# Adding the row maxima to the turned attention scores: selection matmuls in place of a transfer into the stacks

## The edit

The maxima's parts are laid out in 128 columns (48 used, the others zero), transposed and copied whole into MT, which now has 128 rows. Each head has a selection tile PICK, 128 rows by 128 columns, with ones in the three rows that hold this head's parts. After the four stack matmuls of a quarter, four matmuls with PICK as the stationary side and MT as the moving side add the maxima into the same bank. The transfer of MT and its semaphores are gone, the key side of the stacks is cleared to zero in place of ones, and the stack matmuls of both directions use all 128 rows. VectorE builds PICK ahead of its first statistics.

```diff
-                if nxt and nxt.att:
-
-                    wait(sp, *all_to("mT_ready", nxt.n))
-                    sp.dma_start(QKS[MAX_AT:128, nxt.turn % STACKS, :, 0, :], MT[:, nxt.n % 2, :])\
-                      .then_inc(sem[f"m_stacked{nxt.turn % STACKS}"], 16)
...
+            nc.vector.memset(MPARTS[:, :, :].rearrange("s p c -> s (p c)").bitcast(F32), 0.0).then_inc(sem["m_cleared"], 1)
+            nc.vector.tensor_reduce(PICK1[:, :], tile("ident")[:, 0:MROWS * H].rearrange("p (m h) -> p h m", m=MROWS),
+                                    AX.X, ALU.add).then_inc(sem["pick_steps"], 1)
+            dve.wait_ge(sem["pick_steps"], 1)
+            nc.vector.tensor_copy(PICK[:, :, :], PICK1[:, :].unsqueeze(2).to_broadcast([128, H, 128])).then_inc(sem["pick_steps"], 1)
...
             def copy_maxima(it):
                 wait(dve, *all_to("mT_psum", it.n))
-                if it.n >= 2 and ITEMS[it.n - 2].att:
-                    wait(dve, *m_stacked(ITEMS[it.n - 2]))
-                nc.vector.tensor_copy(MT[:, it.n % 2, :], M_BANK[0:MROWS * H, 0:S // 2].bitcast(BF16)).then_inc(sem["mT_ready"], 1)
+                wait(dve, *all_to("st_psum", it.n - 2))
+                nc.vector.tensor_copy(MT[:, it.n % 2, :], M_BANK[:, 0:S // 2].bitcast(BF16)).then_inc(sem["mT_ready"], 1)
...
             def turned_scores(it, u):
 
-                if u == 0:
-                    wait(pe, *m_stacked(it))
                 wait(pe, *at("exp_done", it.n, u - 1))
                 bank = T_BANK[u % 2]
                 if it.masked:
                     mask(it, bank, True)
                 for i in range(4):
+
                     h = 4 * i + u
-                    last = nc.tensor.matmul(bank[0:it.keys, i * S:(i + 1) * S], stack_of(it, h, 1, 128, it.keys),
-                                            stack_of(it, h, 0, 128, S), start=not it.masked, stop=True, skip_group_check=True)
+                    nc.tensor.matmul(bank[0:it.keys, i * S:(i + 1) * S], stack_of(it, h, 1, it.keys),
+                                     stack_of(it, h, 0, S), start=not it.masked and i == 0, stop=False, skip_group_check=True)
+                if u == 0:
+                    wait(pe, *all_to("mT_ready", it.n))
+                for i in range(4):
+                    last = nc.tensor.matmul(bank[0:it.keys, i * S:(i + 1) * S], PICK[:, 4 * i + u, 0:it.keys],
+                                            MT[:, it.n % 2, :], start=False, stop=True, skip_group_check=True)
                 last.then_inc(sem["st_psum"], 1)
```

More of the change, by code:

```diff
@@ L31 @@
 MROWS = 3
-MAX_AT = 128 - MROWS
-ONE_ONE = 1 + 0x3F80 * 2.0 ** -23
 STACKS = 4
@@ L136 @@
         "c_eps", "c_rstd", "c_normed", "c_psum", "cn_psum", "c_ready", "cn_ready", "mask_steps", "mask_psum", "mask_relu",
-        "mask_neg", "mask_exp", "stored")
+        "mask_neg", "mask_exp", "stored", "m_cleared", "pick_steps")
 def count(name, n, more=0):
@@ L198, in xattn_kernel @@
         MRES = sb("MRES", [S, 2, H])
-        MPARTS = sb("MPARTS", [S, 2, MROWS, H], BF16)
-        MT = sb("MT", [MROWS * H, 2, S], BF16)
+        MPARTS = sb("MPARTS", [S, 2, 128], BF16)
+        MT = sb("MT", [128, 2, S], BF16)
+        PICK1 = sb("PICK1", [128, H])
+        PICK = sb("PICK", [128, H, 128], BF16)
         PT = sb("PT", [128, 2, H, S])
@@ L231, in xattn_kernel @@
                for name in [*RISES, *ONCE, *(f"w_loaded{i}" for i in range(len(LOADS))),
-                            *(f"stacked{i}" for i in range(STACKS)), *(f"m_stacked{i}" for i in range(STACKS)), *(f"stack_cleared{i}" for i in range(STACKS))]}
+                            *(f"stacked{i}" for i in range(STACKS)), *(f"stack_cleared{i}" for i in range(STACKS))]}
         def at(name, n, more=0):
@@ L243, in stacked @@
             return sem[f"stacked{it.turn % STACKS}"], 16 * len(PRODUCTS) * (it.turn // STACKS + 1)
-        def m_stacked(it):
-            return sem[f"m_stacked{it.turn % STACKS}"], 16 * (it.turn // STACKS + 1)
         def x_done(n):
@@ L263, in clear_stack @@
             for rows in (slice(32, 64), slice(64, 128)):
-                for which, value in ((0, 0.0), (1, ONE_ONE)):
-                    engine.memset(QKS[rows, i, :, which, :].bitcast(F32), value).then_inc(sem[f"stack_cleared{i}"], 1)
+                for which in (0, 1):
+                    engine.memset(QKS[rows, i, :, which, :].bitcast(F32), 0.0).then_inc(sem[f"stack_cleared{i}"], 1)
         def col(name, k=0):
@@ L439, in _ @@
             nc.vector.tensor_copy(IDENT_B[:, :], tile("ident")).then_inc(sem["consts_copied"], 1)
+            nc.vector.memset(MPARTS[:, :, :].rearrange("s p c -> s (p c)").bitcast(F32), 0.0).then_inc(sem["m_cleared"], 1)
[3 more added lines that the diff above has]
+            nc.vector.tensor_copy(PICK[:, :, :], PICK1[:, :].unsqueeze(2).to_broadcast([128, H, 128])).then_inc(sem["pick_steps"], 1)
+            dve.wait_ge(sem["m_cleared"], 1)
             dve.wait_ge(sem["consts_set"], 8)
@@ L483, in split_maxima, with part @@
                 p = it.n % 2
+                def part(j):
+                    return MPARTS[:, p, j * H:(j + 1) * H]
                 if k == 0:
@@ L486, in split_maxima @@
                     wait(dve, *all_to("mT_psum", it.n - 2))
-                    nc.vector.tensor_copy(MPARTS[:, p, 0, :], NEGM[:, p, :]).then_inc(sem["m_split"], 1)
+                    nc.vector.tensor_copy(part(0), NEGM[:, p, :]).then_inc(sem["m_split"], 1)
                 elif k == 1:
                     wait(dve, *at("m_split", it.n, 1))
-                    nc.vector.tensor_tensor(MRES[:, p, :], NEGM[:, p, :], MPARTS[:, p, 0, :], ALU.subtract).then_inc(sem["m_split"], 1)
+                    nc.vector.tensor_tensor(MRES[:, p, :], NEGM[:, p, :], part(0), ALU.subtract).then_inc(sem["m_split"], 1)
                 elif k == 2:
                     wait(dve, *at("m_split", it.n, 2))
-                    nc.vector.tensor_copy(MPARTS[:, p, 1, :], MRES[:, p, :]).then_inc(sem["m_split"], 1)
+                    nc.vector.tensor_copy(part(1), MRES[:, p, :]).then_inc(sem["m_split"], 1)
                 else:
                     wait(dve, *at("m_split", it.n, 3))
-                    nc.vector.tensor_tensor(MPARTS[:, p, 2, :], MRES[:, p, :], MPARTS[:, p, 1, :], ALU.subtract)\
-                      .then_inc(sem["m_parts"], 1)
+                    nc.vector.tensor_tensor(part(2), MRES[:, p, :], part(1), ALU.subtract).then_inc(sem["m_parts"], 1)
             def copy_maxima(it):
                 wait(dve, *all_to("mT_psum", it.n))
-                if it.n >= 2 and ITEMS[it.n - 2].att:
-                    wait(dve, *m_stacked(ITEMS[it.n - 2]))
-                nc.vector.tensor_copy(MT[:, it.n % 2, :], M_BANK[0:MROWS * H, 0:S // 2].bitcast(BF16)).then_inc(sem["mT_ready"], 1)
+                wait(dve, *all_to("st_psum", it.n - 2))
+                nc.vector.tensor_copy(MT[:, it.n % 2, :], M_BANK[:, 0:S // 2].bitcast(BF16)).then_inc(sem["mT_ready"], 1)
             def row_max(it, u):
@@ L954, in mask, with stack_of @@
                                  MASK[:, m, :].unsqueeze(1).to_broadcast([S, 4, S]), start=True, stop=False, skip_group_check=True)
-            def stack_of(it, h, which, depth, width):
-                return QKS[0:depth, it.turn % STACKS, h, which, 0:width]
+            def stack_of(it, h, which, width):
+                return QKS[:, it.turn % STACKS, h, which, 0:width]
             def scores(it, u):
@@ L971, in scores @@
                     h = 4 * i + u
-                    last = nc.tensor.matmul(bank[:, i * it.keys:(i + 1) * it.keys], stack_of(it, h, 0, MAX_AT, S),
-                                            stack_of(it, h, 1, MAX_AT, it.keys), start=not it.masked, stop=True, skip_group_check=True)
+                    last = nc.tensor.matmul(bank[:, i * it.keys:(i + 1) * it.keys], stack_of(it, h, 0, S),
+                                            stack_of(it, h, 1, it.keys), start=not it.masked, stop=True, skip_group_check=True)
                 last.then_inc(sem["s_psum"], 1)
             def turned_scores(it, u):
-                if u == 0:
-                    wait(pe, *m_stacked(it))
                 wait(pe, *at("exp_done", it.n, u - 1))
@@ L995, in turn_maxima @@
                 wait(pe, *all_to("y_read", it.n - (2 if kind_is(item(it.n - 2), "moe") else 3)))
-                nc.tensor.transpose(M_BANK[0:MROWS * H, 0:S // 2].bitcast(BF16),
-                                    MPARTS[:, it.n % 2, :, :].rearrange("p m h -> p (m h)"), IDENT_B[:, :]).then_inc(sem["mT_psum"], 1)
+                nc.tensor.transpose(M_BANK[:, 0:S // 2].bitcast(BF16),
+                                    MPARTS[:, it.n % 2, :], IDENT_B[:, :]).then_inc(sem["mT_psum"], 1)
             def sums(it, r):
@@ L1119, in _ @@
                     pe.wait_ge(sem["consts_copied"], 3)
+                    pe.wait_ge(sem["pick_steps"], 2)
                 if n == -SLOTS + 2:
```

## The program it belongs to

```python
q = (x @ Wq).reshape(B, S, H, 8)
k = (ctx @ Wk).reshape(B, T, H, 8)
v = (ctx @ Wv).reshape(B, T, H, 8)
scores = jnp.einsum('bqhd,bkhd->bhqk', q, k) * SCALE
attn = jax.nn.softmax(scores, axis=-1)
out = jnp.einsum('bhqk,bkhd->bqhd', attn, v).reshape(B, S, 128) @ proj_w + proj_b
x = x + out
```

## Where the time went without the edit

| what | value |
|---|---|
| median of 3 runs | 516.66 us (512.78 to 516.74) |
| profiled execution, span of its slowest core | 510.8 us |
| PE busy / weight loads busy | 383.2 us (75%) / 309.4 us (61%) |
| DVE / ACT / POOL busy | 280.7 / 206.2 / 101.2 us |
| mean granted TensorE clock of that core | 0.913 |
| transfers into stacks | 216 of products (64 KB), 36 of maxima (12 KB) |

### Its profile

How to read it: one execution, slowest core, us unless ns; L and a number is a source line. 1 busy time by engine, 2 the same in 40 slices (tenths; PEclk the granted TensorE clock), 3 DMA queues, 4 the chain that set the end, 5 groups by cost and what they waited for, 6 DMA issues and landing times.

```text
span 510.8 us, 13011 instructions; the slowest of 8 cores (494.7 to 510.8 us)
## 1 busy us (share of the span) xinstructions
PE 383.2 (75%) x4828; PEld 309.4 (61%) x4828; DVE 280.7 (55%) x929; ACT 206.2 (40%) x519; POOL 101.2 (20%) x175
## 2 busy tenths in 40 slices
PE   1459776777686878878999999885678548977686
PEld 0337555556574656657998898554556426655566
DVE  6556665654566776774422434764754235666442
ACT  1214343353343453445555566242333403342244
POOL 7321133211211232110000110122311201132110
PEclk9999888899978996899999999998988866997779
DMA  5675664550656332200000220515320353453300
GB/s 143 88 117 106 124 97 99 102 196 15 82 95 53 47 59 40 35 4 2 1 2 5 29 31 13 54 24 45 37 31 2 27 37 34 49 46 39 33 2 21
DMA packets 59060, 26.35 MB, mean 52 GB/s; under 512 B 50215, under 2 KB 56488, under 8 KB 58920
## 3 DMA queue, kind: packets, MB, share of 16 engines
q1 hardware_dynamic: 59000, 25.54, 34.2%
HBM read 10.02 MB, written 0.26 MB: 20 GB/s over the span
## 4 chain that ended last, share of the span: by engine, by line
issue 78%; POOL 16%; PE 2%; DMA 2%; ACT 1%; SPq 0%; POOLq 0%; DVE 0%; ACTq 0%
POOL PARTS L426 5%; POOL RSTD L402 4%; POOL XB L418 4%; POOL PT L421 3%; DMA ROW<-rows 2%; PE OB L1040 1%; PE T L1027 1%; POOL GATE L413 1%; ACT PT L840 0%; PE OB L1007 0%; PE MB L1017 0%; ACT L840 0%; POOLq L417 0%; POOL CRSTD L406 0%; POOLq L147 0%
## 5 line engine op out<-in xcount | busy, mean ns | idle before, releaser
L792 ACT ACTIVATE PT<-T 77x512 f32<-77x512 f32 (+1 forms) x144 | 81.1, 592 | 111.9 <-PE T L986 110.0
L508 DVE TENSOR_REDUCE NEGM<-S 128x4 f32<-128x308 f32 (+1 forms) x144 | 83.0, 595 | 26.9 <-PE S L972 25.6
L972 PE MATMUL S<-QKS 125*128 125x128 bf16 (+1 forms) x576 | 54.3, 232 | 37.4 <-DMA QKS<-PARTS 35.4
L972 PEld LDWEIGHTS S<-QKS 125*128 125x128 bf16 x576 | 40.6, 112 | 54.9 <-DMA QKS<-PARTS 39.4
L402 POOL TENSOR_TENSOR RSTD<-VE,NHALF 128x1 f32<-128x1 f32 x55 | 30.1, 548 | 210.9 <-DVE VE L456 210.9
L986 PE MATMUL T<-QKS 128*128 128x128 bf16 (+1 forms) x576 | 57.6, 236 | 8.7 <-DMA QKS<-MT 5.3
L426 POOL TENSOR_TENSOR PARTS<-QK,PARTS 128x256 bf16<-128x256 f32 x36 | 24.1, 669 | 184.6 <-ACT PARTS L827 184.6
L515 DVE RECIPROCAL REC<-OB 128x128 f32<-128x128 f32 x36 | 34.5, 957 | 40.4 <-PE OB L1007 40.3
L799 ACT ACTIVATE XT<-A,COL 128x128 f32<-128x128 f32 x55 | 25.2, 458 | 74.2 <-PE A L917 74.1
L986 PEld LDWEIGHTS T<-QKS 128*128 128x128 bf16 (+1 forms) x576 | 42.9, 117 | 19.0 <-ACT PT L792 6.4
L917 PE MATMUL A<-TILE,XN 128*128 128x128 f32 x55 | 19.9, 361 | 42.9 <-DVE XN L462 39.8
(11 more groups left out here) (125 smaller groups left out, 550.0 us busy)
## 6 DMA issues: line engine op xcount, KB each, us to landing
QKS<-PARTS SPq DMA_DIRECT2D x216, 64.0 KB
W<-weights SPq DMA_DIRECT2D x14, 512.0 KB, 4.9
ROW<-rows SPq DMA_DIRECT2D x1, 896.0 KB, 8.6
W<-weights SPq DMA_DIRECT2D x3, 256.0 KB, 6.5
QKS<-QKS SPq DMA_DIRECT2D x1, 640.0 KB, 8.2
QKS<-MT SPq DMA_DIRECT2D x36, 12.0 KB
X<-x SPq DMA_DIRECT2D x1, 320.0 KB, 3.6
TILE<-tiles SPq DMA_DIRECT2D x1, 320.0 KB, 4.6
```

Source lines behind the costliest of these rows:

```text
L508: nc.vector.tensor_reduce(NEGM[:, it.n % 2, u:H:4], S_BANK[u % 2][:, 0:4 * it.keys].rearrange("p (h k) -> p h k", h=4), AX.X, ALU.max, neg ...
L792: nc.scalar.activation(PT[0:it.keys, it.n % 2, 4 * u:4 * u + 4, :].rearrange("p h s -> p (h s)"), T_BANK[u % 2][0:it.keys, :], ACT.Exp, sc ...
L972: last = nc.tensor.matmul(bank[:, i * it.keys:(i + 1) * it.keys], stack_of(it, h, 0, MAX_AT, S), stack_of(it, h, 1, MAX_AT, it.keys), star ...
```

## Measured

The kernel now needs 2.9% less time.

The changed kernel takes 497.71 us (496.27 to 498.54, 4 runs) beside 516.18 us for the kernel before (512.78 to 516.74, 4 runs). The ratio is 0.9705, with a 95% interval of 0.9648 to 0.9763: some 15 us faster, where 523 us and slower was forecast.

What follows compares the result with a forecast made beforehand. No engine was taken as saturated; in attention steps TensorE works in fixed order with brief stops. Terms 14 + 2 - 5 - 2 = +9 us, less some 3 us for the clock, gave 523 us, range 512 to 534 us.

Steps and rivals of the forecast that it cites:

- the start: Before the first statistics VectorE builds the selection tiles, about 1.8 us; counted as 2 us, part hidden by later transfers.
- The forecast's own way to a faster kernel: Selections 5 us on the path, earlier products save 10, lost wait 6, start 2: 508 us; faster by over 1%: 0.13.
- about 0.4 us per attention item: Attention steps on TensorE: 576 selection matmuls take 30 us, of which 36 x 0.4 = 14 us lengthen the path.
- 3 us for the clock: Whole kernel: some 3 us less if the busier TensorE keeps its clock up more of the time.
- lost wait for the maxima's transfer: TensorE waited for the maxima's transfer only 8.8 us in four places; 5 us expected back.
- held product transfers, issued earlier: Transfer queue, freed of 84.7 us waiting for copied maxima, issues held last products about 1.5 us earlier: 2 us more saved.

## Looking back

### Why the prediction was wrong

The forecast was 523 us, slower; measured was a ratio of 0.9705, some 501 us on the same footing. The main cause of the gain is that a transfer was taken off the way from the row maxima to the turned scores, together with the transfer queue's and TensorE's waits for it, and that the matmuls which replace it (the selections, which add the maxima to the scores in the same bank) cost nothing on the path. The changed kernel has a ratio of 0.9705 to the kernel before; with the queue's wait, the 12 KB transfer and TensorE's wait for its landing all put back, and the selections kept, it is 0.9945. That is 2.4 points, 12 us of the 15 us (+/- 1.0 point, the intervals in quadrature). The remaining 0.5 points, 3 us, agree with what 576 matmuls added to the kernel before gave by themselves, 0.9947 (0.9905 to 0.999), though 0.9945 with its interval of 0.9866 to 1.0024 can't be told from 1. The forecast summed to 6 us slower and 15 us faster was measured; the steps below account for these 21 us: some 14 us on the selections and the clock together, 5 us on the lost transfer and the queue, 2 us on the start. The forecast's own way to a faster kernel ended at 508 us, still 7 us above what was measured, as it too kept a cost for the selections (5 us) and gave the clock nothing.

Point by point:

- **The forecast put about 0.4 us per attention item, 14 us in all, on the path for the selections. This step failed, and it was the largest.** Their size was right: 0.22 us for four at full clock, where 0.21 us was taken. But the sum went by durations at a fixed clock. 576 matmuls of the same kind added alone to the kernel before gave a ratio of 0.9947 (0.9905 to 0.999), 3 us faster and not 14 us slower. Two things paid for their 30 us, in about equal parts: TensorE was busy only 14.4 us longer (397.6 against 383.2 us), with the clock at 0.936 and 0.947 on the two dies and shorter f32 matmuls, and its time without a matmul fell by 18.9 us (from 127.6 to 108.7 us). The forecast let 16 of the 30 us fall into gaps and kept 14 us on the path; what it left out of that term was the clock. In the kernel before, TensorE spent some 87 us of the 505 us at 1.2 GHz (mean granted clock 0.914). From 376 to 440 us the clock was 0.79 with TensorE busy 44.3 of the 64 us; from 255 to 300 us it was 1.00 with 42.7 of the 45 us busy. With the selections 51 us are at the lower level (0.948). An estimate of what that gives back: 36 us fewer at half speed, with TensorE busy 75% of the time, 36 x 0.75 / 2 = 13.5 us of TensorE time. The Trainium skill, page "TensorE: Matmul & The Clock Gate", part 1, says of the clock gate that "the default state is throttled, and activity releases the throttle"; the clocks of these runs agree, 0.914 without the added matmuls and 0.936 to 0.967 with them.
- **The sum took only 3 us for the clock.** The effect was named but undersized, by the estimate above. Ten matmuls that compute nothing ahead of each of 55 transposes, which overwrite them, raised the clock from 0.914 to 0.950 and gave a ratio of 0.9926 (0.987 to 0.9982). That gain isn't firm, as the median of all ten executions was that of the kernel before (514.57 and 514.5 us); it is firm that they cost nothing.
- **The free first dose isn't a rule for more.** Doing each selection twice (with half weights, so that the sums stay) cost 2.3 points, 12 us. The clock rose once more, to 0.956 and 0.967 on the two dies, but TensorE was busy 23.8 us longer than in the changed kernel and stood only 15.1 us less. A likely reason, argued from durations and not isolated: a quarter of 8 matmuls passes in 0.45 us, within the 0.592 us of ScalarE's exponential that it runs beside, while 12 would take about 0.67 us and set the pace themselves. ScalarE's waits for the turned scores agree: 125.2 us, against 105.9 us with each selection done once.
- **The lost wait for the maxima's transfer was credited with 5 us.** The mechanism was right, the size too small. With the queue's wait and the transfer in both kernels, TensorE's wait for its landing alone moved the ratio from 0.9791 to 0.9945, 8 us (1.5 +/- 1.2 points), although the list of waits names the transfer for only 3.1 us in 3 places with the wait (the interval of the 8 us is 2 to 14 us and so includes 3.1 us). The forecast took 5 of "8.8 us in four places", which was a misreading: that figure adds the weight loads' waits to those of the matmuls. TensorE's matmuls waited for this transfer 5.3 us in two places and 2.2 us in two others, ahead of the masks, 7.5 us in all. It is likely that a late start of the turned scores comes back further on, as later projections and later product transfers; that chain was not followed through.
- **The held product transfers, issued earlier, were to give 2 us more.** Whether they do can't be told: with the queue's old wait put back alone the kernel stayed at 0.973 (0.9641 to 0.982), against 0.9705, and with the transfer back in the queue too, though TensorE didn't wait for it, it was 0.9791. Each step is within its uncertainty. The products themselves did come earlier, and TensorE's waits for them fell from 39.1 to 27.0 us in the median over the cores. With the queue's wait back they were 33.4 us and with the transfer too 36.0 us, while the time hardly moved: fewer waits for a transfer aren't yet time won.
- **The start was counted at 2 us.** TensorE's first matmul came 1.5 us later (12.13 against 10.64 us), as counted, but the first turned scores started 3.4 us sooner (35.17 against 38.52 us), 2.20 us of it since the wait for the maxima's transfer ahead of them is gone. So this term didn't show as a loss; the start was not put back by itself.

### What to carry to other kernels

A small transfer between two engines' steps can cost far more than its 12 KB suggest, by the waits on its landing; here it was the better trade to let TensorE do the same by work of 0.2 us a piece. When TensorE's mean granted clock is below 1 and it often stands, don't count added matmuls at a fixed clock: here the first 30 us were free, half by a higher clock and half by time in which TensorE had stood, and the next 30 us cost 12 us. Measure the added work alone, as filler in the old kernel, before it is held against a change.

### What was not expected of the hardware

- 550 matmuls that compute nothing cost nothing: the mean granted clock rose from 0.914 to 0.950, and the ratio was 0.9926 (0.987 to 0.9982), with a median of all executions equal to that of the kernel before.
- 576 more selections in the changed kernel cost 2.3 points, where 576 matmuls added to the kernel before cost nothing: one and the same instruction had two prices.
- A wait that the list of waits puts at 3.1 us moved the kernel by 8 us (1.5 +/- 1.2 points).
- With the queue's wait put back, the last of six transfers was issued 6.6 us instead of 4.3 us after the first, and TensorE waited 33.4 us instead of 27.0 us for such transfers; the ratio changed by 0.25 points (+/- 1.1).
